# Recurrence scan with 64-row solves, split copies and values summed by TensorE; expert turn and affinity in one matmul

## What was changed

In the scan: values are loaded without gaps between heads and put into PSUM by eight matmuls against the identity, ahead of the state's reads, which accumulate on them. Both halves of the channels stand side by side in the 64 rows, with zeros from those matmuls where a half has no part, so one solving matmul takes 64 rows and 32 columns instead of two of 32 rows and 16 columns: 32 matmuls a chunk, before 64. R is copied half by ScalarE, half by VectorE. The running decayed product gets one more column, which carries the decay from the chunk's start, so that the decayed reads come out of the products themselves and are copied by ScalarE; the chain of 15 prefixes and the multiply by it go. Keys by token stand partly between read and solve, and the columns are spread anew. In the experts: the identity and the centroids stand side by side, one matmul turns a block and gives its affinities, X is read directly; aggregation of the statistics and the table of blocks move behind other steps of the next phase.

```diff
+            def values(n, banks):
+                y = n // VC
+                pe.wait_ge(values_loaded[y % 2], 16 * 16 * (y // 2 + 1))
+                for a in range(C2):
+                    for i in banks:
+                        nc.tensor.matmul(ps_R[rows32(2 * (n % 2) + a), i, :].rearrange("p (b a d) -> p a b d", b=BATCH, a=C2)[:, a], ident[rows16(i), rows32(i)],
+                                         V[y % 2][rows16(i), n % VC, :, a, :], start=True, stop=False)
...
             def read_state(n):
...
-                for b in range(BATCH):
-                    for a in range(C2):
-                        for i in range(4):
-                            mm = nc.tensor.matmul(ps_R[rows32(2 * odd + a), i, 32 * b:32 * b + 32], AQ[g % 2][rows32(i), (C2 * b + a) * CU + c, :, :].rearrange("p x t -> p (x t)"),
-                                                  S[rows32(i), :, b, a, :], start=True, stop=True)
-                mm.then_inc(r_psum, 1)
+                values(n, range(4))
+                for h in range(2):
+                    for b in range(BATCH):
+                        for a in range(C2):
+                            for i in range(2 * h, 2 * h + 2):
+                                mm = nc.tensor.matmul(ps_R[rows32(2 * odd + a), i, 64 * b + 32 * a:64 * b + 32 * a + 32], AQ[g % 2][rows32(i), (C2 * b + a) * CU + c, :, :].rearrange("p x t -> p (x t)"),
+                                                      S[rows32(i), :, b, a, :], start=False, stop=(b == BATCH - 1))
+                    mm.then_inc(r_psum, 1)
 
             def solve(n):
...
-                for e in range(2):
-                    for i in range(4):
-                        for b in range(BATCH):
-                            for a in range(C2):
-                                mm = nc.tensor.matmul(ps_U[rows32(b), a, 64 * e + HD * i:64 * e + HD * i + HD], ZT[rows32(2 * odd + a), c // 2, :, 16 * e + 4 * i + b],
-                                                      R[rows32(2 * odd + a), b, e, i, :], start=True, stop=True)
+                here = slice(64 * (n % 2), 64 * (n % 2) + 64)
+                for h in range(2):
+                    pe.wait_ge(r_rest if h else r_done, n + 1)
+                    for i in range(2 * h, 2 * h + 2):
+                        for e in range(2):
+                            for b in range(BATCH):
+                                mm = nc.tensor.matmul(ps_U[rows32(b), e, :].rearrange("p (a i v) -> p i a v", a=C2, i=4)[:, i], ZT[here, c // 2, :, 16 * e + 4 * i + b],
+                                                      R[here, i, b, :, HD * e:HD * e + HD], start=True, stop=True)
...
+            def decayed_reads(g, d0):
+                n = CH * g + d0
+                act.wait_ge(prod_done, n + 2)
...
+                nc.scalar.activation(out, two, ACT.Copy).then_inc(aq_part, 1)
+
+            def reads(n):
...
+                act.wait_ge(r_psum, 2 * n + 1)
+                nc.scalar.activation(R[here, 0:2].rearrange("p i b a d -> p i (b a d)"), ps_R[here, 0:2], ACT.Copy).then_inc(r_done, 1)
...
-            def add_values(n):
...
+            def rest_of_reads(n):
                 here = slice(64 * (n % 2), 64 * (n % 2) + 64)
-                nc.vector.tensor_tensor(R[here].rearrange("p b e i v -> p i (b e) v"), ps_R[here].rearrange("p i (w v) -> p i w v", v=HD),
-                                        V[y % 2][here, n % VC // 2].rearrange("p b (e i v) -> p i (b e) v", e=2, v=HD), ALU.add).then_inc(r_done, 1)
+                dve.wait_ge(r_psum, 2 * n + 2)
+                nc.vector.tensor_copy(R[here, 2:4].rearrange("p i b a d -> p i (b a d)"), ps_R[here, 2:4]).then_inc(r_rest, 1)
...
-                    nc.vector.tensor_tensor(out[:, :, :, 0:L], both(aq_in[q][:])[:, :, :, d:CH],
-                                            decayed[:, :, 0:L].unsqueeze(1).to_broadcast([P, 2, HB * CU, L]), ALU.mult).then_inc(prod_done, 1)
+                    nc.vector.tensor_tensor(out[:, :, :, 0:1 + L], both(aq_in[q][:])[:, :, :, d - 1:CH],
+                                            decayed[:, :, 0:1 + L].unsqueeze(1).to_broadcast([P, 2, HB * CU, 1 + L]), ALU.mult).then_inc(prod_done, 1)
...
-            def prefixes(g, t):
-                dve.wait_ge(prefix_done, (CH - 1) * g + t - 1)
-                nc.vector.tensor_tensor(prefix[g % 2][:, :, t:t + 1], prefix[g % 2][:, :, t - 1:t], tokens(f_in[g % 2][:])[:, :, t:t + 1],
-                                        ALU.mult).then_inc(prefix_done, 1)
...
```

and in the experts' first phase:

```diff
-                        nc.scalar.activation(XS, X[:, :, ds(n * NT, NT)], ACT.Copy).then_inc(staged, 1)
...
-                        for k in range(TC):
-                            for c in range(C2):
-                                nc.tensor.transpose(ps_x[h][:, k, P * c:P * c + P], XS[:, c, P * k:P * k + P], ident[:])
-                        for k in range(TC):
-                            for c in range(C2):
-                                mm = nc.tensor.matmul(ps_aff[:, ds(n * TC + k, 1), :].rearrange("p k e -> p (k e)"),
-                                                      XS[:, c, P * k:P * k + P], cent[:, c, :],
-                                                      start=(c == 0), stop=(c == C2 - 1))
...
+                    for q in range(TC * C2):
+                        k, c = divmod(q, C2)
+                        s, v = divmod(q, SLOTS)
+                        mm = nc.tensor.matmul(ps_x[n % 2][:, s, WIDE * v:WIDE * v + WIDE], X[:, c, NT * n + P * k:NT * n + P * k + P], turner[:, c, :],
+                                              start=True, stop=True)
```

More of the change, by code:

```diff
@@ L261, in recurrence_stage @@
         aq_in = pair("aq", [P, 2, HB, UT])
-        decayed = pb.sb("decayed", [P, HB * CU, CH])
-        prod = pb.sb("prod", [P, 4, 2, HB, PAIRS, 2, CH])
-        prefix = pair("prefix", [P, HB * CU, CH])
+        decayed = pb.sb("decayed", [P, HB * CU, 1 + CH])
+        prod = pb.sb("prod", [P, 4, 2, HB, PAIRS, 2, 1 + CH])
+        end = pair("end", [P, HB * CU])
         AQ = pair("AQ", [P, HB * CU, 2, CH])
@@ L409, in keys_by_token @@
                     for b in range(BATCH):
-                        mm = nc.tensor.matmul(out[rows16(b), P * a:P * a + P], decayed[:, (C2 * b + a) * CU + c, :], ident[:], start=True, stop=True)
+                        mm = nc.tensor.matmul(out[rows16(b), P * a:P * a + P], decayed[:, (C2 * b + a) * CU + c, 1:], ident[:], start=True, stop=True)
                 mm.then_inc(x_full, 1)
+            def values(n, banks):
[5 more added lines that the diff above has]
+                                         V[y % 2][rows16(i), n % VC, :, a, :], start=True, stop=False)
             def read_state(n):
                 g, c = divmod(n, CU)
+                odd = n % 2
                 pe.wait_ge(aq_done, g + 1)
+                pe.wait_ge(aq_part, CH // 2 * (g + 1))
                 if n:
@@ L464, in _ @@
                 read_state(n)
+                if more:
+                    for x in KEYS_READ[c]:
+                        keys_by_token(g + 1, x)
                 solve(n)
                 if more:
+                    for x in KEYS_SOLVE[c]:
+                        keys_by_token(g + 1, x)
                     for d in PRODUCTS_A[c]:
@@ L545, in _ @@
                     edges(g + 1)
+                reads(n)
+                if more:
+                    for d in PRODUCTS_A[c]:
+                        if d % 2:
+                            decayed_reads(g + 1, d - 1)
                 errors(n)
@@ L555, in _ @@
                         if d % 2:
+                            decayed_reads(g + 1, d - 1)
                             grams(g + 1, d - 1)
-                    for x in KEYS_B[c]:
+                    for x in KEYS_READ[c]:
+                        keys_by_token(g + 1, x)
+                    for x in KEYS_SOLVE[c]:
                         keys_by_token(g + 1, x)
@@ L571, in products @@
                 out = prod[:, n % 4].rearrange("p x h c y t -> p x (h c y) t")
[L572 to L576, removed]
+                if d > 1:
+                    dve.wait_ge(prod_done, n)
+                if d == 1:
+                    nc.vector.tensor_tensor(decayed[:, :, 1:1 + L], tokens(k_in[q][:])[:, :, 0:L], tokens(f_in[q][:])[:, :, d:CH], ALU.mult).then_inc(decay_done, 1)
+                elif d:
+                    nc.vector.tensor_tensor(decayed[:, :, 0:1 + L], decayed[:, :, 0:1 + L], tokens(f_in[q][:])[:, :, d - 1:CH], ALU.mult).then_inc(decay_done, 1)
@@ new lines, in whole_decay @@
+            def whole_decay(g):
+                q = g % 2
+                if g >= 2:
+                    dve.wait_ge(ds_done, CU * (g - 1))
+                    dve.wait_ge(r_psum, 2 * CU * (g - 1))
+                nc.vector.tensor_tensor(end[q][:], decayed[:, :, 0], tokens(f_in[q][:])[:, :, CH - 1], ALU.mult).then_inc(end_done, 1)
+                dve.wait_ge(end_done, g + 1)
```

(91 more changed lines are left out.)

134 lines of the change are left out of this document (68 added, 66 removed).

## The computation

```
# experts, per token
aff   = tokens @ centroids.T            # 8 numbers
e     = argmax(aff); alpha = sigmoid(max(aff))
y     = expert_e(layernorm(tokens))     # then scaled by alpha and added

# recurrence, per head, chunk of 16 tokens; decay from the chunk's start
R     = [a*decay ; q*decay] @ S + [v ; 0]     # "reads" of the state, plus values
U     = inverse(I - lower(grams)) @ R         # "solve": errors, and outputs
S     = S * decay_of_whole_chunk + keys_decayed_to_end.T @ U
```

## Baseline

| | before |
|---|---|
| median of 3 runs | 3487.4 us |
| lowest and highest | 3478.19 and 3490.81 us |
| the profiled execution's own time | 3482.38 us |
| its span | 3480.6 us |
| TensorE matmul busy | 2428.4 us (70%) |
| VectorE busy | 1779.4 us (51%) |
| ScalarE busy | 1149.3 us (33%) |
| GpSimd busy | 377.9 us (11%) |

### Profiler output for the unedited kernel

How to read it: one execution, slowest core, us unless ns; L and a number is a source line. 1 busy time by engine, 2 the same in 40 slices (tenths; PEclk the granted TensorE clock), 3 DMA queues, 4 the chain that set the end, 5 groups by cost and what they waited for, 6 DMA issues and landing times. The chain is left out here.

```text
span 3480.6 us, 77107 instructions
## 1 busy us (share of the span) xinstructions
PE 2428.4 (70%) x33266; PEld 1517.3 (44%) x33267; DVE 1779.4 (51%) x2420; ACT 1149.3 (33%) x1553; POOL 377.9 (11%) x243
## 2 busy tenths in 40 slices
PE   5753277787758886188883993566666558777998
PEld 2322166676334445155662452444444433443443
DVE  4771622177437661311115337888888635675122
ACT  3652122443435652033331552111111124344232
POOL 1772000000002220300004000000000000232000
PEclk9875588797879995599996996556565569898999
DMA  3224244100100005100002333111110031000000
GB/s 118 78 86 127 50 98 98 57 1 1 48 18 1 0 1 194 65 29 29 27 27 61 123 145 103 36 42 42 41 41 16 18 106 37 4 0 1 12 12 24
DMA packets 192265, 175.64 MB, mean 50 GB/s; under 512 B 26736, under 2 KB 162496, under 8 KB 191456
## 3 DMA queue, kind: packets, MB, share of 16 engines
q1 hardware_dynamic: 188896, 162.79, 15.1%
q0 software_dynamic: 3072, 8.39, 0.8%
HBM read 101.90 MB, written 69.21 MB: 49 GB/s over the span
## 5 line engine op out<-in xcount | busy, mean ns | idle before, releaser
L437 PE MATMUL recB_ps_scan<-recB_R,recB_ZT 32*32 32x16 f32 x8192 | 110.3, 228 | 166.6 <-DVE recB_R L625 118.0
L1806 PE MATMUL moeC_ps_h<-moe_W,top_x_stream 128*128 x320 | 150.0, 612 | 44.4 <-ACT top_x_stream L1857 44.4
L437 PEld LDWEIGHTS recB_ps_scan<-recB_R,recB_ZT 32*32 32x32 f32 x8192 | 101.7, 155 | 174.3 <-issue 168.5
L1905 DVE TENSOR_TENSOR top_x_stream<-moeC_ps_y,top_x_stream 128x256 f32<-128x256 f32 x40 | 17.0, 425 | 287.6 <-PE moeC_ps_y L1825 287.6
L401 PE MATMUL recB_ps_e<-recB_prod,recB_pick_head 128*32 128x224 f32 (+7 forms) x2048 | 128.4, 416 | 49.3 <-DVE recB_prod L581 40.8
L581 DVE TENSOR_TENSOR recB_prod<-recB_aq,recB_decayed 128x1920 f32<-128x1920 f32 (+14 forms) x120 | 147.9, 1232 | 21.7 <-PE recB_ps_e L401 10.0
L1825 PE MATMUL moeC_ps_y<-moe_W,top_x_stream 128*128 x640 | 146.4, 382 | 2.6 <-ACT top_x_stream L1870 2.6
L533 ACT ACTIVATE recB_U<-recB_ps_scan 128x256 f32<-128x256 f32 x64 | 24.6, 384 | 361.0 <-PE recB_ps_scan L437 361.0
L1825 PEld LDWEIGHTS moeC_ps_y<-moe_W,top_x_stream 128*128 128x128 f32 x640 | 122.7, 192 | 36.5 <-issue 21.5
L3061 PE MATMUL ffn_ps_h<-top_x_stream,later_w_fc 128*128 (+1 forms) x256 | 115.3, 605 | 5.0 <-ACTq L3100 5.0
L401 PEld LDWEIGHTS recB_ps_e<-recB_prod,recB_pick_head 128*32 128x32 f32 x2048 | 76.0, 159 | 85.2 <-issue 66.5
(11 more groups left out here) (498 smaller groups left out, 5666.2 us busy)
## 6 DMA issues: line engine op xcount, KB each, us to landing
moe_W<-in_L_ffn_w SPq DMA_DIRECT2D x16, 1024.0 KB
sorted_in<-top_zeros SPq DMA_DIRECT2D x1, 5120.0 KB, 27.8
top_x_stream<-sorted_in SPq DMA_DIRECT2D x40, 128.0 KB, 2.1
sorted_out<-top_x_stream SPq DMA_DIRECT2D x40, 128.0 KB, 1.7
top_x_stream<-in_x SPq DMA_DIRECT2D x1, 4096.0 KB
del_vb<-delA_vb SPq DMA_DIRECT2D x8, 512.0 KB, 2.7
del_q<-delA_y_q SPq DMA_DIRECT2D x8, 512.0 KB, 3.5
del_k<-delA_y_k SPq DMA_DIRECT2D x8, 512.0 KB, 4.3
```

Of the source, the lines that this page charges most:

```text
L437: mm = nc.tensor.matmul(ps_U[rows32(b), a, 64 * e + HD * i:64 * e + HD * i + HD], ZT[rows32(2 * odd + a), c // 2, :, 16 * e + 4 * i + b], ...
L1806: mm = nc.tensor.matmul(ps_h[q][:, 512 * n:512 * n + 512], rowsT[:, q, c, :], W1[:, ds(e, 1), c, 512 * n:512 * n + 512].rearrange("p e f - ...
```

## A guess before measuring

The prediction took SyncE's weight loads to bound the experts' phase, VectorE the units preparing the next, and the state chain the last unit; 25 + 38 + 9 + 4 = 76 us gave 3411 us, range 3382 to 3442.

## Timing with the edit

Faster: a run takes 2.3% less time than it did.

The changed kernel takes 3402.06 us, the median of 4 runs (3399.29 to 3408.51), beside 3482.8 us before: 0.9771 of it, with a 95% interval of 0.9741 to 0.98. In a later comparison the same kernel took 3399.26 us beside 3482.95 us, 0.9764 (0.9732 to 0.9797). The profiled execution after took 3399.29 us, with a span of 3397.6 us, 83.0 us shorter than the span before.

A forecast was written before the change was run, and what follows sets the result against it.

The forecast's parts named there:

- two large terms: The forecast's largest gains: 25 us in the experts' first phase and 38 us in seven scan units that prepare the next.
- The experts: Experts' first phase: ends near 1372 us with SyncE's weight loads, 24 us earlier; about 1 more from hidden steps: 25 us.
- The units that prepare the next: Seven scan units, bound by VectorE: some 4 us less work and 1 to 2 us less idle each, 38 us.
- The last unit: Scan's last unit, bound by the chain through the state: 1.1 us a chunk shorter, 9 us in all.
- The start of the scan: Start of the scan, also VectorE's: 4 us gained.
- The rival, 3540 us: Scan: ScalarE twice in the chain and the values' matmuls cost 2 us net over 64 chunks, 128 us; slower: chance 0.03.

## Afterwards

### Why the prediction was right, and where its reasons were not

The forecast was 3411 us (3382 to 3442) and the kernel took 3402, 0.9771 of before (0.9741 to 0.98). The sum held; one of its two large terms was right for its reason, the other was right in size and wrong in its reason, which is luck.

**The main cause.** Of the gain of 81 us, 25 are the experts' and some 50 the scan's. The scan's gain hangs on one thing: the solve on 64 rows, which gives TensorE 32 solving matmuls a chunk for 64. With the solve alone put back on 32 rows and all else as changed, the 63 chunks from the first new state to the last took 625.8 us, for 625.5 before and 575.1 with the whole change. It gains not by less work, since the solve's matmuls were busy 110.8 us after and 110.3 before, but by shorter stands of TensorE in the midst of its runs, for nothing that the profile shows: in the last unit 17.1 us before, 3.6 after, 17.8 with the solve put back. 24 matmuls (48 records) whose results no one uses, put into seven of the last unit's chunks of the changed kernel, raised these stands from 3.6 to 16.1 us and lengthened the unit from 51.5 to 66.6 us. The stands lie 126 to 128 matmul records apart, or a multiple of that, in the last unit of every kernel, and each ended 1.2 to 1.6 us after a 16 KB packet of instructions had come in: TensorE waited for its next block of about 256 instructions. The 64-row solve alone in the kernel before was not run; with it taken out of the changed kernel, the rest of the scan's changes gained nothing.

**The experts: 25 us forecast.** The forecast was that the phase would end with SyncE's issue of weight loads in place of the statistics' aggregation behind the turns of TensorE and ScalarE. It did, 0.9 us after the last issue, with the DMA engines 98% busy meanwhile; the phase went from 65.8 to 41.5 us between barriers, and the kernel with this part alone took 3449.1 us beside 3474.2 (0.9927, interval 0.9903 to 0.9951). TensorE's records were priced at 0.21 us from records of 8 columns, 16 of which make 3.4 us and not the 3.6 that was said. They were cheaper still, 17.5 us for 128 where 29 was said, under a granted clock of 0.88 (before 0.50); they were in the shadow of the issue, so that changed nothing.

**The units that prepare the next: 38 us forecast, 36.7 measured, for the wrong reason.** This is the step that failed: "in the scan a unit that prepares the next one is bound by VectorE". VectorE was relieved by 20.2 us over 55 chunks, where 4 us a unit, 28 in all, were forecast; the forecast's own terms come to 3.2 us a unit (4.1 and 2.3 off, 3.2 on), and the copy of half of R was no cheaper than the sum, 686 ns both. With the prefixes and their multiply given back to it, 18.8 us of work, the 55 chunks grew by only 3.9 us, and VectorE then had as much work as before the change (486.9 us for 488.3) in 32.8 us less time. With VectorE relieved and the solve on 32 rows they took 557.3 us, for 560.4 before. A busy share of 89% (80.9 of 91 us) had been read as the limit. VectorE was idle for 72.1 us over the 55 chunks, and TensorE's stands for nothing shown, 86.9 us there before and 19.2 after, were passed over. Not all of the 67.7 us between them was felt, since TensorE's wait for the new state grew from 11.4 to 51.8 us. That a smaller relief of VectorE and a larger gain from TensorE add up to the forecast is luck.

**The last unit: 9 us forecast, 13.7 measured.** The forecast took "half of a solve of 1.72 us a chunk" off the chain. The fastest undisturbed solve took 1.57 us before with 128 records and 1.44 after with 64, so nearly nothing. TensorE's wait for R shrank from 0.87 to 0.49 us, since ScalarE's half was ready first, and the values ahead of the reads cost 0.6 us where 0.4 was said: from the new state to the end of the reads 1.64 us before and 2.26 after. Less its stands, the unit was 48.1 us before and 47.9 after. The work along the chain gave nothing, the stands all. The 95 us that the forecast read as the last unit began 29 us ahead of it; the unit itself was 65.2 us with 13.8 us of VectorE's work, so that it was not VectorE's is true all the more.

**The start of the scan: 4 us forecast, 3.0 measured**, with 3.3 us less work for VectorE (66.1 us for 69.4). With the prefixes given back to it the start was 1.9 us longer.

**The rival, 3540 us.** It held that ScalarE's second place in the chain, behind its copies, and the values' matmuls would hold each chunk up by 2 us more than they save. ScalarE had 65 us more work over the 55 chunks (148.2 for 83.3) and never became the limit: TensorE's solve waited 20.9 us for ScalarE's half of R and 28.6 us for VectorE's in the whole scan.

### What to carry to other kernels

Where TensorE runs hundreds of tiny matmuls between two semaphores, look in the waits for the idle time that has no releaser, and in the timeline for a run of equal matmuls cut in two; then count the records from one cut to the next. Joining matmuls can pay for their number alone, even if each takes as much longer. And a busy share of 89% does not make an engine the limit: give it some work back, or take some away, and see whether the stretch follows. Of 18.8 us given back to VectorE here, with 34.8 us taken off ScalarE, 3.9 were felt.

### What the runs showed of the hardware

- TensorE stood for 0.2 to 2.5 us at a time in the last unit's runs of small matmuls, and for up to 3.7 us in the 55 chunks before it, with all inputs there. In the last unit the stands came to 2.6 to 4.1 us with 1664 matmuls and as many weight loads, and to 16.1 to 17.9 us in four kernels with 2000 to 2176. With 2048 placed in another way they were 8.2 us, so where the edges fall counts too.
- These stands are the arrival of instructions. All 82 in the last units of eight traces lie 126 to 128 matmul records apart, or a multiple of that, and ended 1.2 to 1.6 us after a 16 KB packet of the instruction queue had come in. In the last unit before, that queue moved 17 such packets; 2048 matmuls and 2048 weight loads are 16 times 256 instructions. In the 63 chunks no two packets started less than 3.2 us apart. The unit without its stands was 48.1 us before, an estimate of 3.0 us for each of its 16 blocks, which is less than that; after, 47.9 us for 13 blocks, 3.7 us each, which is more.
- The Trainium skill, "Runtime: NRT & Kernel Launch", section "Instruction fetch mechanics", says that an engine's instructions are refilled in blocks of 16 KiB, 256 instructions, and that crossing a block's edge is mostly hidden. The trace agrees on the blocks. On the hiding it differs: 17.1 of 65.15 us stood open, and for runs of such small matmuls the measurement decides.
- In the fastest undisturbed solves of the last unit a matmul record on 64 rows and 32 columns came every 22.5 ns (64 in 1.44 us), one on 32 rows and 16 columns every 12.3 ns (128 in 1.57 us), at a granted clock of 0.50 (1.2 GHz) both times. Twice the rows and twice the columns in one took about twice the time.
- A VectorE copy of 64x512 out of PSUM took 686 ns in the mean, the same as the sum with a second operand from SBUF that it replaces. ScalarE's copy of the same size took 592 ns.
